# Two spectral convolutions: forward and inverse transforms in array tiles of 64 rows and 32 columns

**Profile.** One profiled execution on the slowest core, in us unless ns is written; L12 is line 12 of the kernel. 1 busy time (PEld: TensorE's weight loads), 2 busy tenths in 40 slices (PEclk: granted clock), 3 DMA queues, 4 the chain that ended last, 5 costly groups with the idle time before them and its releaser, 6 DMA issues. The chain is left out here.

```text
span 2402.1 us, 51519 instructions
## 1 busy us (share of the span) xinstructions
PE 1869.0 (78%) x14100; PEld 1415.6 (59%) x14100; DVE 1663.9 (69%) x4126; ACT 1559.9 (65%) x3843; POOL 594.5 (25%) x653
## 2 busy tenths in 40 slices
PE   3999638677777999999879698000978886789998
PEld 2666427677766999998557576000356632357843
DVE  5777787799966888886445477776677387357246
ACT  2777513377778888887757586853866554676566
POOL 1444332155520000000600000032256421136211
PEclk9999969799999999999989899555999998899999
DMA  4000100300000000000000011531312143222057
GB/s 158 1 0 0 47 8 0 126 15 0 0 1 0 2 0 0 0 0 1 0 1 0 18 69 54 140 96 51 127 70 83 35 140 106 107 79 92 9 176 244
DMA packets 65009, 123.37 MB, mean 51 GB/s; under 512 B 10672, under 2 KB 13744, under 8 KB 63280
## 3 DMA queue, kind: packets, MB, share of 16 engines
q1 hardware_dynamic: 60624, 121.51, 14.6%
q10 hardware_dynamic: 4320, 1.09, 0.2%
HBM read 63.85 MB, written 58.72 MB: 51 GB/s over the span
## 5 line engine op out<-in xcount | busy, mean ns | idle before, releaser
L1351 PE MATMUL bank<-l_pt,X 128*128 128x128 f32 x2176 | 265.0, 275 | 0.0
L1285 DVE SCALAR_TENSOR_TENSOR X<-X 128x256 f32<-128x256 f32 x544 | 227.1, 479 | 45.9 <-ACT X L1314 45.7
L1351 PEld LDWEIGHTS bank<-l_pt,X 128*128 128x128 f32 x2176 | 253.7, 192 | 0.0
L1314 ACT ACTIVATE X<-X 128x256 f32 (+1 forms) x544 | 231.9, 500 | 3.3 <-PEq L1166 3.3
L1464 ACT ACTIVATE l_q<-X,l_pt 128x128 f32 (+1 forms) x384 | 157.2, 482 | 32.3 <-POOL l_q L1718 20.9
L1101 PE MATMUL bank<-X,l_q 128*128 128x128 f32 x1280 | 158.1, 280 | 12.5 <-DVE l_q L1022 10.5
L1101 PEld LDWEIGHTS bank<-X,l_q 128*128 128x128 f32 x1280 | 149.6, 194 | 15.3 <-DVE l_q L1022 10.8
L1393 POOL TENSOR_TENSOR Y<-Y,X 128x512 f32 x32 | 40.0, 1269 | 467.2 <-ACT X L1428 467.2
L1022 DVE SCALAR_TENSOR_TENSOR l_q<-X,l_q 128x256 f32<-128x256 f32 x288 | 147.8, 575 | 3.3 <-ACT l_q L1127 3.3
L2096 PE MATMUL bank<-l_ws_parts,l_pj_high 64*128 64x256 f32 x1024 | 127.3, 309 | 27.3 <-POOL l_pj_low L2081 13.2
L1340 PE MATMUL bank<-c_eye,X 128*128 128x128 f32 x1088 | 142.9, 275 | 6.1 <-DVE X L1285 6.1
(11 more groups left out here) (303 smaller groups left out, 5239.6 us busy)
## 6 DMA issues: line engine op xcount, KB each, us to landing
chunks_kept<-l_nz_x SPq DMA_DIRECT2D x64, 256.0 KB, 2.0
gates_kept<-l_pj_g SPq DMA_DIRECT2D x64, 256.0 KB, 2.0
l_ot_x<-chunks_kept SPq DMA_DIRECT2D x64, 256.0 KB, 3.5
l_ot_g<-gates_kept SPq DMA_DIRECT2D x64, 256.0 KB, 3.9
X<-in_x SPq DMA_DIRECT2D x4, 2048.0 KB, 14.3
x_kept<-Y SPq DMA_DIRECT2D x8, 1024.0 KB, 12.0
chunks_kept<-l_q SPq DMA_DIRECT2D x32, 256.0 KB, 2.0
l_q<-chunks_kept SPq DMA_DIRECT2D x32, 256.0 KB, 2.7
```

Of the source, the lines that this page charges most:

```text
L1285: last = dve.scalar_tensor_tensor(out=values[:, g % 2, n, :], in0=t.xs_flat[:, ds(2 * p + 1, 1), :].rearrange("p a n -> p (a n)"), scalar= ...
L1314: ins = act.activation(values[:, g % 2, n, :], t.xs_flat[:, ds(2 * p, 1), :].rearrange("p a n -> p (a n)"), ACT.Identity, scale=t.v[:, ds( ...
L1351: mm = pe.matmul(m.ps[4 + 2 * par + b][:, 0:N], v_sb[:, g % 2, b, n * P:(n + 1) * P], t.pt[:, b, 4 * g + n, :], start=(g == 0 and n == 0), ...
```

**Old kernel.**

| what | value |
|---|---|
| time, median of 3 | 2403.34 us (2401.88 to 2408.96) |
| the profiled execution | 2403.96 us, span 2402.1 us |
| busy, whole span | PE 1869.0, PEld 1415.6, DVE 1663.9, ACT 1559.9, POOL 594.5 us |
| L1543 (columns to modes) | first start 1214.5 us, last 1487.9 us; 512 passes |
| 1280 to 1340 us, first convolution | PE 60.00, DVE 31.12, ACT 41.31 us busy; granted clock 1.00 |

**Task.**

```python
def _spectral_conv(x, w2, oh, ow):
    w = w2[..., 0] + 1j * w2[..., 1]
    ...
    X = jnp.fft.rfft2(x, norm='forward')
    Xk = jnp.concatenate([X[:, :, :mh, :mw], X[:, :, -mh:, :mw]], axis=2)
    Yk = jnp.einsum('bixy,ioxy->boxy', Xk, w)
    ...
    return jnp.fft.irfft2(out, s=(oh, ow), norm='forward')
...
m = _fno_layer(an, m0cw, m0sw, H, W, inner_norm=True, act=True)
m = _fno_layer(m, m1cw, m1sw, H, W, inner_norm=True, act=False)
```

**Patch.** The forward transform to modes is made per batch entry (64 partitions in, 68 columns) into one bank per entry. The inverse along rows goes in column tiles of 32, four to a bank. The inverse to pixels goes in four 64x64 tiles of 256 columns each, into two banks. The layouts of `u_sb`, `scaled` and the constants follow, and the banks of u, z and modes are no longer doubled.

```diff
...
             if s < NS - 1:
                 iw[1, s, b, b] = -f * np.sin(a) if s else f * np.cos(a)
     c["iw"] = iw.reshape(P, P)
+    c["fw_b"] = np.concatenate([fw[b, :, :, :, b].reshape(W, -1) for b in range(B)], 0)
+    c["iw_b"] = np.tile(iw[:, :, 0, 0].reshape(C, W), (2, 1))
     s0 = np.sqrt(2048.0)
     wt = np.full((32, NQ), 2 * s0)
     wt[:, 0], wt[16, 0], wt[:, 16:] = s0, 2 * s0, s0 / 2
...
 
     a = Arena(t.q_region, t.work.shape[1])
     stage, pre = a.take(2, ROWS, N), a.take(4, ROWS, N)
-    u_sb = a.take(2, ROWS, 2 * B * NU)
-    scaled = a.take(2, ROWS, B * NS)
+    u_sb = a.take(2, B, ROWS, 2 * NU)
+    scaled = a.take(2, B, ROWS, NS)
     z_sb = a.take(2, CH)
     k = m.consts
-
-    def bank_u(par, half):
-        return m.ps[2 * par + half][:, 0:2 * 2 * B * NU].rearrange("p (r u) -> p r u", r=2)
+    u_banks, z_bank, mode_bank = m.ps[0:2], m.ps[2], m.ps[3][:, 0:B * ROWS * NS]
+    outs = [m.banks[:, 4 + 2 * par:6 + 2 * par, 0:2 * N] for par in range(2)]
 
     def run(eng, step):
 
...
                 dve.wait_ge(s.cv_modes, c + 1)
                 if not isinstance(c, int) or c >= 2:
                     dve.wait_ge(s.cv_z, c - 1)
-                dve.tensor_tensor(scaled[:, par].rearrange("p r (s b) -> p r s b", b=B),
-                                  m.ps[4 + par][:, 0:ROWS * B * NS].rearrange("p (r s b) -> p r s b", r=ROWS, b=B),
-                                  table.unsqueeze(1).unsqueeze(3).to_broadcast([P, ROWS, NS, B]), ALU.mult).then_inc(s.cv_scaled, 1)
+                dve.tensor_tensor(scaled[:, par].rearrange("p b r s -> p (b r) s"), mode_bank.rearrange("p (n s) -> p n s", s=NS),
+                                  table.unsqueeze(1).to_broadcast([P, B * ROWS, NS]), ALU.mult).then_inc(s.cv_scaled, 1)
 
             def finish(c, par):
                 dve.wait_ge(s.cv_out, c + 3)
-                dve.tensor_copy(m.X[:, ds(c * CH, CH)], m.ps[6 + par][:, :]).then_inc(s.cv_done, 1)
+                dve.tensor_copy(m.X[:, ds(c * CH, CH)].rearrange("p (k n) -> p k n", k=2), outs[par]).then_inc(s.cv_done, 1)
                 dve.wait_ge(s.cv_done, c + 3)
                 moments_of_rows(dve, m, m.X, c)
 
...
             def columns_to_modes(c, four):
                 par = four % 2
                 pe.wait_ge(s.cv_stage, c + 1)
+                if not isinstance(c, int) or c:
+                    pe.wait_ge(s.cv_u_sb, 2 * c)
                 for r in range(ROWS):
-                    mm = pe.matmul(bank_u(par, r // 2)[:, r % 2, :], (pre[:, four] if first else stage[:, par])[:, r, :], k["fw"][:, :],
-                                   start=True, stop=True)
+                    for b in range(B):
+                        half = slice(b * W, (b + 1) * W)
+                        mm = pe.matmul(u_banks[b][:, r * 2 * NU:(r + 1) * 2 * NU], (pre[:, four] if first else stage[:, par])[half, r, :],
+                                       k["fw_b"][half, :], start=True, stop=True)
                 mm.then_inc(s.cv_u, 1)
 
             def modes(c, par):
                 pe.wait_ge(s.cv_u_sb, 2 * c + 2)
-                u = u_sb[:, par].rearrange("p r (i s b) -> p i r s b", i=2, b=B)
+                u = u_sb[:, par].rearrange("p b r (i s) -> p i (b r) s", i=2)
                 for i, part in enumerate("ri"):
-                    mm = pe.matmul(m.ps[4 + par][:, 0:ROWS * B * NS], k["fin_" + part][:, :], u[:, i, :, 0:NS, :],
-                                   start=(i == 0), stop=(i == 1))
+                    mm = pe.matmul(mode_bank, k["fin_" + part][:, :], u[:, i, :, 0:NS], start=(i == 0), stop=(i == 1))
                 mm.then_inc(s.cv_modes, 1)
 
             def rows(c, par):
                 pe.wait_ge(s.cv_scaled, c + 1)
-                inverse_rows(pe, m, par, scaled).then_inc(s.cv_z, 1)
+                if not isinstance(c, int) or c:
+                    pe.wait_ge(s.cv_z_sb, c)
+                for b in range(B):
+                    for q in range(2):
+                        at = slice((2 * b + q) * H, (2 * b + q + 1) * H)
+                        for pair in range(2):
+                            for part in range(2):
+                                rows_of = slice((2 * pair + part) * 32, (2 * pair + part + 1) * 32)
+                                mm = pe.matmul(z_bank[rows_of, at], scaled[:, par, b, 2 * pair + q, 1 - part:NS - part],
+                                               k["ih"][:, part * H:(part + 1) * H], start=True, stop=True)
+                mm.then_inc(s.cv_z, 1)
 
             def outputs(c, par):
                 pe.wait_ge(s.cv_z_sb, c + 1)
                 pe.wait_ge(s.cv_done, c + 1)
-                pe.matmul(m.ps[6 + par][:, :], k["iw"][:, :], z_sb[:, par], start=True, stop=True).then_inc(s.cv_out, 1)
+                pe.sem_inc(s.cv_begun, 1)
+                for q in range(2):
+                    for pair in range(2):
+                        b, half = (q + pair) % 2, slice(pair * W, (pair + 1) * W)
+                        mm = pe.matmul(m.ps[4 + 2 * par + pair][b * W:(b + 1) * W, 0:2 * N], k["iw_b"][half, :],
+                                       z_sb[half, par, b * 2 * N:(b + 1) * 2 * N], start=True, stop=True)
+                mm.then_inc(s.cv_out, 1)
 
             def step(c, four):
                 par = four % 2
...
         def _(act):
             def copies(c, par):
                 act.wait_ge(s.cv_u, c + 1)
-                for half in range(2):
-                    act.copy(u_sb[:, par, 2 * half:2 * half + 2, :], bank_u(par, half)).then_inc(s.cv_u_sb, 1)
+                for b in range(B):
+                    act.copy(u_sb[:, par, b].rearrange("p r u -> p (r u)"), u_banks[b][:, 0:ROWS * 2 * NU]).then_inc(s.cv_u_sb, 1)
 
             def normed(c, four):
                 if not isinstance(c, int) or c >= 4:
...
                     copies(c + 1, 1 - par)
                 act.wait_ge(s.cv_z, c + 1)
                 act.wait_ge(s.cv_out, c + 1)
-                act.copy(z_sb[:, par], m.ps[2 * par][:, :]).then_inc(s.cv_z_sb, 1)
+                act.copy(z_sb[:, par], z_bank[:, :]).then_inc(s.cv_z_sb, 1)
                 if first:
                     if within(c, 3):
                         prepare(c + 3, (four + 3) % 4)
...
```

More of the change, by code:

```diff
@@ L1819, in _ @@
                         step(dve, dve.tensor_tensor(t.b3, t.b3, extra, ALU.add))
-        cv = "cv_stage cv_u cv_u_sb cv_modes cv_scaled cv_z cv_z_sb cv_out cv_done cv_part cv_pre"
+        cv = "cv_begun cv_stage cv_u cv_u_sb cv_modes cv_scaled cv_z cv_z_sb cv_out cv_done cv_part cv_pre"
         for k in range(2):
```

**Effect.** Change in run time: -0.24%.

| what | before | after |
|---|---|---|
| time, median of 20 | 2404.39 us | 2398.20 us (2391.60 to 2403.21) |
| ratio, 95% interval | | 0.9976 (0.9967 to 0.9985) |
| the profiled execution, span | 2402.1 us | 2392.4 us |
| TensorE matmul passes | 14100 | 16020 |
| busy PE, PEld, DVE, ACT | 1869.0, 1415.6, 1663.9, 1559.9 us | 1861.5, 1398.2, 1660.9, 1558.6 us |

A forecast was written before the change was run, and what follows sets the result against it. The prediction took TensorE to bound both convolutions; savings of 14 us in the first and 10 us in the second summed to 24 us, so 2379 us, with 2356 to 2404 expected in 8 cases of 10.

The forecast's parts named there:

- TensorE bounds both convolutions without a gap: Both convolutions: TensorE runs without a gap, 3.90 us per one-chunk step, 64 steps making about 250 of the 2403 us.
- the single banks: Banks no longer doubled in the convolutions: they add no wait that the order doesn't impose already.
- Outputs shorter by 0.4 us, changes of tile shape longer by 0.2: Per step: outputs as eight passes in 64x64 tiles save 0.4 us; two more shape changes cost about 0.1 each.
- The row from attention: Basis for the outputs: attention's eight passes in four 64x64 tiles of 256 columns end within 0.66 us, against 1.02.
- Half the columns should make it 0.6 to 1.1, so I take 0.25 off: Columns-to-modes per step: sixteen passes 68 columns wide, against a row with 128 columns in 1.16 us; saves 0.25 us.
- The inverse along rows stays at 1.03 us: Inverse along rows, per step: twice the passes, four at a time instead of two, so left at 1.03 us.
- the way to slower: Inverse along rows: 32 passes run two at a time, about 1.7 instead of 0.86 us; time near 2429 us.
- The second convolution can't fall much below 3.6 us per step: Second convolution: ScalarE, busy 3.34 us per step, and VectorE hand chunks round, limiting a step to about 3.6 us.
- 64 steps at one saving each: Both convolutions: 32 steps saving 0.45 us each make 14 us in the first, 32 saving 0.3 make 10 in the second.

**Why the prediction was wrong.**

The direction held and the size didn't: the prediction took 24 us off, and the kernel became 6.2 us faster (2404.39 to 2398.20 us, ratio 0.9976). The time lies inside the given range, but 18 of the 24 us didn't come. The main cause: the forward transform, on which the change saves half of the arithmetic, got no shorter. Per chunk it took 1.02 us before and 1.04 after, because its passes are paced by loading 128 stationary columns each, and the change halved only the streamed columns. A step fell by 0.16 us where 0.45 was forecast for the first convolution and 0.3 for the second; that makes 14 of the 18 us, and most of the other 4 went in the opening steps.

- **TensorE bounds both convolutions without a gap.** It held. TensorE was busy 60.00 of 60 us before and 90.00 of 90 after, so the single banks added no wait that shows there, and both convolutions fell to the same step, 3.73 to 3.74 us per chunk from 3.90.
- **Outputs shorter by 0.4 us, changes of tile shape longer by 0.2.** The sum held: from start to start the outputs fell from 0.86 to 0.60 us and the modes ahead of them grew from 0.99 to 1.09, together -0.16 against -0.2 forecast. The 0.60 us holds the change of shape behind the outputs: where the forward ran in 64x64 tiles too, so that no change followed, the outputs took 0.49 us. That makes 0.37 us for the tiles and about 0.1 for each of the two changes, as priced. The row from attention, eight passes in 64x64 tiles in 0.66 us, carried over exactly. A change of tile shape showed its price again with the tiled forward alone, where the outputs grew from 0.86 to 0.94 us because another shape followed. The Trainium skill, TensorEngine Tiling (Array Packing), Key Properties, says that a change of tiling mode drains the engine; these 0.08 to 0.10 us fit that, though no run here shows the drain itself.
- **"Half the columns should make it 0.6 to 1.1, so I take 0.25 off."** This step failed. The prediction had a row from attention, sixteen passes of 128 columns in two row tiles in 1.16 us, and assumed that the streamed columns set it. Those passes load 128 stationary columns just as the new ones do, so the row bears on the new forward as it stands: with 68 streamed columns the sixteen passes took 1.11 us. With 34 streamed columns, the other half left out, the sixteen loads still took 0.97 us and the forward 1.02. With 64 stationary columns and 68 streamed ones the loads took 0.58 us and the forward 0.62, a step 3.18, and the program 2370.52 us in its one execution, 28 us less than the change (it leaves out half of the columns, so it shows the pace and is no way to go). In the trace the sixteen loads of 128 columns start in pairs, one in each row tile, eight pairs within 0.97 - 0.19 = 0.78 us, so a pair every 0.11 us; the block-diagonal forward started a pass of 136 streamed columns every (1.09 - 0.28) / 7 = 0.116 us. Eight times 0.11 and 0.116 are near 0.89 and 0.93 us, so the tiled form could win some 0.04 us, and a change of shape costs more than that. The Trainium skill, TensorE: Matmul & The Clock Gate, LDWEIGHTS (loading the stationary operand), says that a weight load's time goes by its columns and not by its rows. The trace agrees: the medians are 188 to 190 ns for 64 or 128 rows of 128 columns, 132 for 64x64, 110 for 128x32.
- **The inverse along rows stays at 1.03 us.** It held, with 1.01: 32 passes in four column tiles took 1.08 us to the last result, and the way to slower (two tiles at a time, 1.7 us) didn't come. Each of its loads has only 32 columns, and all 32 start within 0.81 us.
- **The second convolution can't fall much below 3.6 us per step.** This limit wasn't reached after the change (3.73). With the forward's stationary columns halved it was: 3.55 us in the mean of 29 steps, with TensorE waiting for VectorE's scaling (0.62 us in one step).
- **64 steps at one saving each.** This failed in the smaller part. The steps at full clock saved 0.16 us, 10 us in all, but from first scaling to last the convolutions went only from 120.63 to 118.54 and from 121.23 to 117.45 us, 5.9 us together. The prediction had no term for the opening steps, in which the granted clock is still at its lower level: the first two steps of the first convolution took 10.37 us after the change against 7.72 before.

Taken apart: tiled outputs and inverse with the forward put back on all rows gave 2398.15 us, the whole change 2398.20, the tiled forward alone 2417.07, slower than before (2405.36 beside the first and the last). The gain in time comes from the outputs: from start to start the inverse gave only 0.02 us of a step.

The later rise of the clock goes with the tiled forward. Between 8 and 9 us behind a convolution's first forward pass the granted clock was 0.50 in all six openings in which the forward ran in two row tiles with 128 stationary columns (the whole change, the tiled forward alone, and the tiled forward with 34 streamed columns), and 1.00 in the six others (the kernel before, the forward put back on all rows, and the tiled forward with 64 stationary columns). With the tiled forward alone the first two steps of the first convolution took 9.55 us, with the forward on all rows 7.63, against 10.37 after the change and 7.72 before. The mean granted clock over the span was 0.9075 in the median of 20 executions after the change and of 4 with the tiled forward alone, 0.910 in 10 of the kernel before and in 7 with the forward on all rows. What stays open is why the clock rises later with that forward: each opening was read from one trace, and nothing was run that holds the clock alone.

**What to carry to other kernels.**

Before splitting a block-diagonal product into row tiles, set the stationary columns of each pass beside the streamed ones: with a fresh load for every pass, in these float32 products, the longer of the two paced it, and halving the shorter bought nothing. Here 128 columns to load (0.11 us) and 136 to stream (0.116 us) were nearly equal before the change, so halving only the streamed ones left the pace where it was. That spoke for tiling the outputs (64 stationary, 256 streamed) and against tiling the forward (128 stationary, 68 streamed). Count about 0.1 us, as measured here, for each change of tile shape in a step, and the first steps after a pause apart from the others.

**What the runs showed of the hardware.**

With 34 streamed columns in the forward passes the granted clock stayed at 0.50 from the start of the first convolution for over 100 us, although TensorE's records show it busy 90.00 of 90 us, and a step took 6.85 us instead of 3.71; with it the program took 2440.86 us, more than with anything else tried. In the second convolution of the same execution, which began at 1406.95 us, the clock was 0.50 up to 1418 us and 0.97 in the four microseconds behind that. It is one execution, and why the clock stayed low wasn't tried.
